# FFN1 by half blocks of 256 columns, and attention in six PSUM banks, in a three-layer kernel on eight cores

## The diff under test

FFN1's first seven blocks are taken as 14 halves of 256 outputs. A half needs four weight pieces of 8 chunks by 256 columns; for each piece TensorE goes over all eight tiles, so two tiles share a PSUM bank, 256 columns each. The weight ring is eight pieces, two halves. Evictions are of 256 columns, 112 instead of 56; the residual pieces have 12 buffers instead of four. The bands of the masked product stand in the middle and at the end of a half. The eighth block stays as it was in the attention stage, and its weights and FFN2's lie in the same ring as four pieces of 8 chunks by 512, made from two half-width loads. The attention stage uses six PSUM banks instead of four, and the squares for layer norm 3 are taken in two passes of 2,048 columns after the last addition of a tile, instead of eight of 512 between the GELUs. The first 3,072 columns and the last 512 of a row for the attention stage are loaded separately from the 512 of the seventh block. The host lays the quantized weights out to match. The core of the diff:

```diff
+GEN_MID = {}
+GEN_END = {}
 _s = 3
-for _ob in range(7):
-    for _p in range(4):
-        GEN_AFTER[_ob, _p] = list(range(_s, _s + GEN_N[_ob, _p]))
-        _s += GEN_N[_ob, _p]
+for _h in range(13):
+    GEN_MID[_h] = _s
+    GEN_END[_h] = list(range(_s + 1, _s + (3 if _h in (2, 5, 8) else 2)))
+    _s += 1 + len(GEN_END[_h])
...
+TAIL = {}
+for _k, _j in [("s", 0), ("s", 1), ("a", 0), ("s", 2), ("a", 1), ("s", 3), ("a", 2), ("s", 4),
+               ("a", 3), ("s", 5), ("a", 4), ("s", 6), ("s", 7), ("a", 5), ("a", 6), ("a", 7)]:
+    for _b in range(8 if _k == "a" else 1):
+        TAIL[_k, _j, _b] = len(TAIL)
...
+    xpc = [at(f"xpc{n}", 512, F32, 4, dyn + (32768 + 2048 * n if n < 8 else 22208 + 2048 * (n - 8)))
+           for n in range(NX)]
+    hrow1 = at("hrow1", 2 * D, BF16, 2, dyn + 32768)
...
+    def w1ch(m, cc):
+        o = (m % 8) * 2048 + cc * 256
+        return wring[:, o:o + 256]
+    def w2ch(d, cc):
+        o = (d % 4) * 4096 + cc * 512
         return wring[:, o:o + 512]
...
+    def tail_bank(i):
+        return psb[i % 6] if i % 6 < 4 else psg[i % 6 - 4]
...
+            for h in range(1, NH):
+                sz_load(h + 1)
+                q_load(4 * h + 4)
+                q_load(4 * h + 5)
+                if h == NH - 1:
+                    sz_load(NH + 1)
+                if h % 2 == 1 and h < NH - 1:
+                    for j in range(4):
+                        x_load(h // 2 + 1, j)
+                if h == NH - 1:
+                    row_load(0, 0)
+                    row_load(1, 0)
+                q_load(4 * h + 6)
+                q_load(4 * h + 7)
+                if h % 2 == 0:
+                    for j in range(4, NJ):
+                        x_load(h // 2, j)
...
+            def f1_open(h, k):
+                if h > 0:
+                    t.wait_ge(dv_f1, f1_bank_count(h - 1, k))
+                ob = h // 2
+                q = 32 * (ob % 4)
+                o = (ob // 4) * 512 + (h % 2) * 256
+                t.matmul(psb[k][:].rearrange("p (a o) -> p a o", o=256), halves_bf[q:q + 1, :],
+                         fb_bf[q:q + 1, o:o + 256].unsqueeze(1).to_broadcast([1, 2, 256]),
+                         start=True, stop=False)
+            def f1_chunks(h, g, j):
+                o = (j % 2) * 256
+                for cc in range(8):
+                    ins = t.matmul(psb[j // 2][:, o:o + 256], hTc(j, 8 * g + cc),
+                                   w1ch(4 * h + g, cc), start=False,
+                                   stop=(g == 3 and cc == 7 and j % 2 == 1))
+                if g == 3 and j % 2 == 1:
+                    ins.then_inc(pe_f1, 1)
+            def f1_half(h):
+                for g in range(4):
+                    t.wait_ge(dq, 4 * h + g + 1)
+                    for j in range(NJ):
+                        if g == 0:
+                            if h == 0:
+                                t.wait_ge(ev_d, 2 * j + 2)
+                                t.wait_ge(ev_a, 2 * j + 2)
+                            if j % 2 == 0:
+                                f1_open(h, j // 2)
+                        f1_chunks(h, g, j)
+                    if g == 1 and h in GEN_MID:
+                        gen(GEN_MID[h])
+                for S in GEN_END.get(h, []):
+                    gen(S)
...
+            def tail_open(key, brow, b, lrow):
+                i = TAIL[key]
+                if i >= 6:
+                    t.wait_ge(dv_tl, i - 5)
+                elif i < 4:
+                    t.wait_ge(dv_f1, f1_bank_count(NH - 1, i))
+                else:
+                    t.wait_ge(dv_gen, 32)
                 q = 32 * (b % 4)
-                t.matmul(psb[g % 4][:], lrow[q:q + 1, :],
+                t.matmul(tail_bank(i)[:], lrow[q:q + 1, :],
                          brow[q:q + 1, (b // 4) * 512:(b // 4) * 512 + 512],
                          start=True, stop=False)
...
+            def last_block(js, first=False, last=False):
+                for j in js:
+                    tail_open(("s", j, 0), fb_bf, 7, halves_bf)
+                for i in range(4):
+                    if first:
+                        t.wait_ge(dq, NP1 + 2 * i + 2)
+                    for j in js:
+                        for cc in range(8):
+                            ins = t.matmul(tail_bank(TAIL["s", j, 0])[:], hTc(j, 8 * i + cc),
+                                           w2ch(i, cc), start=False, stop=(i == 3 and cc == 7))
+                        if i == 3:
+                            ins.then_inc(pe_tl, 1)
+                    if last and i < 3:
+                        ins.then_inc(w_rel, 1)
...
+            for h in range(NH):
+                f1_half(h)
+            last_block((0,), first=True)
+            last_block((1,))
             t.wait_ge(at_ld, 16)
             attention(0)
             for j in range(1, 5):
-                slots("f1", 7, 7, (j + 1,), False, False)
+                last_block((j + 1,))
                 attention(j)
-            slots("f1", 7, 7, (6, 7), False, True)
+            last_block((6, 7), last=True)
...
                 v.wait_ge(dq_mul, m + 1)
-                if m >= WR:
-                    old, i = divmod(m - WR, 8)
-                    if i < 7:
-                        v.wait_ge(w_rel, 7 * old + i + 1)
+                if m < NP1:
+                    if m >= 8:
+                        v.wait_ge(pe_f1, 4 * (m // 4 - 1))
+                    w = wring[:, (m % 8) * 2048:(m % 8) * 2048 + 2048].rearrange(
+                        "p (c o) -> p c o", o=256)
+                else:
+                    d = (m - NP1) // 2
+                    if d < 4:
+                        v.wait_ge(pe_f1, 4 * (NH - 1 if d < 2 else NH))
+                    elif d % 4 < 3:
+                        v.wait_ge(w_rel, 3 * (d // 4 - 1) + d % 4 + 1)
+                    elif d == 7:
+                        v.wait_ge(pe_tl, TAIL["s", 7, 0] + 1)
                     else:
-                        v.wait_ge(pe_grp, GID[("f1", old, 7) if old < 8 else ("f2", old - 8, 7)] + 1)
-                w0 = (m % WR) * 2048
-                v.tensor_tensor(wring[:, w0:w0 + 2048].rearrange("p (c o) -> p c o", o=512), qf,
-                                z_sb[:].unsqueeze(1).to_broadcast([128, 4, 512]),
-                                op=ALU.add).then_inc(dq, 1)
+                        v.wait_ge(pe_f2, f2_count(d // 4 - 2, 7))
+                    w = wring[:, (d % 4) * 4096:(d % 4) * 4096 + 4096].rearrange(
+                        "p (c o) -> p c o", o=512)[:, :, half * 256:half * 256 + 256]
+                v.tensor_tensor(w, qf, rows(z_sb), op=ALU.add).then_inc(dq, 1)
...
+            def evict_f1(h):
+                for k in range(4):
+                    v.wait_ge(pe_f1, f1_bank_count(h, k))
+                    for j in (2 * k, 2 * k + 1):
+                        n = 8 * (h // 2) + j
+                        if h % 2 == 0:
+                            v.wait_ge(xp_ld[n % NX], 16 * (n // NX + 1))
+                        x = xpc[n % NX][:, (h % 2) * 256:(h % 2) * 256 + 256]
+                        o = (j % 2) * 256
+                        ins = v.scalar_tensor_tensor(
+                            x, psb[k][:, o:o + 256], 1.0, x, op0=ALU.mult, op1=ALU.add,
+                            accum_out=sums[:, 8 + 15 * j + h:9 + 15 * j + h])
+                    ins.then_inc(dv_f1, 1)
...
+                evict_f1(h - 1)
+                dequant(4 * h + 2)
+                for S in GEN_END.get(h - 1, []):
+                    mask_gen(S)
+                dequant(4 * h + 3)
+                if h in GEN_MID:
+                    mask_gen(GEN_MID[h])
+                dequant(4 * h + 4)
+                dequant(4 * h + 5)
+            evict_f1(NH - 1)
+            for m in range(NP1 + 2, NP1 + 8):
+                dequant(m)
+            evict_last(0)
...
+            def squares_f1(ob):
+                for j in range(NJ):
+                    s.wait_ge(dv_f1, f1_bank_count(2 * ob + 1, j // 2))
+                    if 8 * ob + j > 0:
+                        s.wait_ge(ac_sq1, 8 * ob + j)
+                    n = 8 * ob + j
+                    x = xpc[n % NX][:]
+                    s.activation(junk[:], x, AF.Square,
+                                 accum_out=sqs[:, 8 + 8 * j + ob:9 + 8 * j + ob]).then_inc(ac_sq1, 1)
                     s.dma_start(out=x1_d[j * 128:(j + 1) * 128, ob * 512:(ob + 1) * 512],
-                                in_=x).then_inc(st_x1[n % XR], 16)
-                else:
-                    x = row[:, (j % 3) * D + 3584:(j % 3) * D + D]
-                    s.activation(psg[0][:], x, AF.Square, accum_out=sq_col(2, j, ob)
-                                 ).then_inc(ac_sq, 1)
+                                in_=x).then_inc(st_x1[n % NX], 16)
...
+            def square_row(j):
+                s.wait_ge(dv_tl, TAIL["a", j, 7] + 1)
+                for i in range(2):
+                    if j + i > 0:
```

(142 more changed lines are left out.)

521 lines of the change are left out of this document (195 added, 326 removed).

## The program it belongs to

```python
def ffn(x):                                   # qweight: int32 [4096, 32, 128]
    w = qweight.astype(f32) * scales + scaled_zeros   # dequantized, one scale and zero per 128 inputs
    return x @ w.reshape(4096, 4096).T + bias
def attn(x):
    a = einsum('ds,td->st', w1, w2) * sparse_mask     # 4096 x 4096 masked, a narrow band
    return gelu(x @ a + b2)
x = x + 0.5 * ffn(layernorm(x))               # FFN1
x = x + attn(layernorm(x))                    # attention
x = x + 0.5 * ffn(layernorm(x))               # FFN2, the same weights
```

## Where the time went without the edit

| | |
|---|---|
| median of 3 runs | 1678.28 us (1669.69 to 1683.04) |
| profiled execution | 1658.11 us, span 1656.4 us |
| spans of the 8 cores | 1637.6 to 1656.4 us, granted TensorE clock 0.865 to 0.881 |
| PE busy (matmul) | 1300.3 us, 79% |
| DVE busy | 810.0 us, 49% |
| ACT busy | 223.4 us, 13% |
| chain that ended last | PE 44%, DMA 31%, DVE 13%, issue 6%, ACT 4% |
| DMA | 354.94 MB moved, mean 214 GB/s |

### One profiled run, no edit

One profiled execution on the slowest core, in us unless ns is written; L12 is line 12 of the kernel. 1 busy time (PEld: TensorE's weight loads), 2 busy tenths in 40 slices (PEclk: granted clock), 3 DMA queues, 4 the chain that ended last, 5 costly groups with the idle time before them and its releaser, 6 DMA issues.

```text
span 1656.4 us, 17471 instructions; the slowest of 8 cores (1637.6 to 1656.4 us)
## 1 busy us (share of the span) xinstructions
PE 1300.3 (79%) x6325; PEld 612.8 (37%) x6432; DVE 810.0 (49%) x779; ACT 223.4 (13%) x407; POOL 61.6 (4%) x117
## 2 busy tenths in 40 slices
PE   1126993985968949869689558888799979999999
PEld 1124541542533515325235224433334434444444
DVE  2446125245244252362443545545657786767651
ACT  4553000000100000000000036545000000000000
POOL 2000000000000100000000000000000000000000
PEclk9757996997978969969879858775889989999999
DMA  9998996895997978969967869966766777675751
GB/s 243 253 264 208 199 203 198 195 212 191 213 220 178 226 222 192 217 192 212 212 185 204 275 196 272 291 170 187 231 227 196 261 243 233 219 257 199 248 175 51
DMA packets 146323, 354.94 MB, mean 214 GB/s; under 512 B 75520, under 2 KB 80528, under 8 KB 118592
## 3 DMA queue, kind: packets, MB, share of 16 engines
q1 hardware_dynamic: 109824, 224.42, 44.2%
q0 software_dynamic: 13376, 77.88, 27.1%
q10 hardware_dynamic: 23040, 51.52, 8.3%
HBM read 353.57 MB, written 51.51 MB: 245 GB/s over the span
## 4 chain that ended last, share of the span: by engine, by line
PE 44%; DMA 31%; DVE 13%; issue 6%; ACT 4%; SPq 2%; DVEq 0%; ACTq 0%
PE psb L517 15%; DMA qring<-qw 13%; PE psb L583 9%; DMA x_d<-xpc 8%; DVE qring L656 6%; PE psg L537 6%; DMA xrow<-xp 5%; PE psg L583 4%; PE ptr L583 4%; DVE wring L667 4%; PE psb L551 3%; DMA hT<-hrow 2%; PE psb L500 2%; DMA row<-xn 1%; ACT hrow L875 1%
## 5 line engine op out<-in xcount | busy, mean ns | idle before, releaser
L517 PE MATMUL psb<-wring,hT 128*128 128x512 bf16 x1984 | 496.3, 408 | 165.4 <-DVE wring L667 158.5
L656 DVE TENSOR_TENSOR qring<-qring,s_sb 128x2048 f32<-128x2048 int32 x128 | 292.9, 2288 | 350.7 <-DMA qring<-qw 233.3
L517 PEld LDWEIGHTS psb<-wring,hT 128*128 128x128 bf16 x2048 | 205.3, 103 | 454.2 <-issue 251.5
L667 DVE TENSOR_TENSOR wring<-qring,z_sb 128x2048 bf16<-128x2048 f32 x128 | 293.5, 2293 | 22.2 <-DVE qring L656 21.3
L583 PE MATMUL psb<-wring,hT 128*128 128x512 bf16 x1004 | 243.1, 390 | 8.2 <-DVE wring L667 6.7
L537 PE MATMUL psg<-w2t,w1t 128*128 128x400 bf16 (+4 forms) x1408 | 179.6, 288 | 0.0
L583 PEld LDWEIGHTS psb<-wring,hT 128*128 128x128 bf16 x1024 | 99.0, 99 | 133.7 <-issue 23.9
L537 PEld LDWEIGHTS psg<-w2t,w1t 128*128 128x128 bf16 x1408 | 125.1, 99 | 54.6 <-issue 3.7
L899 ACT ACTIVATE junk<-xpc 128x512 bf16<-128x512 f32 x56 | 35.3, 630 | 719.5 <-DVE xpc L732 716.9
L583 PE MATMUL psg<-wring,hT 128*128 128x512 bf16 x500 | 122.1, 381 | 0.5
L583 PE MATMUL ptr<-wring,hT 128*128 128x512 bf16 x501 | 120.7, 379 | 0.6 <-issue 0.2
(11 more groups left out here) (56 smaller groups left out, 460.2 us busy)
## 6 DMA issues: line engine op xcount, KB each, us to landing
qring<-qw SPq DMA_DIRECT2D x128, 1024.0 KB, 7.0
w1t<-w POOLq DMA_DIRECT2D x32, 1024.0 KB, 20.9
w2t<-w POOLq DMA_DIRECT2D x32, 1024.0 KB, 13.1
xrow<-xp SPq DMA_DIRECT2D x8, 2048.0 KB, 29.8
x_d<-row ACTq DMA_DIRECT2D x8, 2048.0 KB, 7.7
ypc<-x_d SPq DMA_DIRECT2D x64, 256.0 KB, 7.7
y_out<-ypc ACTq DMA_DIRECT2D x64, 256.0 KB, 6.9
xpc<-xn SPq DMA_DIRECT2D x56, 256.0 KB, 12.9
```

Of the source, the lines that this page charges most:

```text
L517: ins = t.matmul(psb[gs[k] % 4][:], hTc(j, c), wch(m, c % 4), start=False, stop=(c == NC - 1))
L656: v.tensor_tensor(qf, qi, s_sb[:].unsqueeze(1).to_broadcast([128, 4, 512]), op=ALU.mult).then_inc(dq_mul, 1)
L667: v.tensor_tensor(wring[:, w0:w0 + 2048].rearrange("p (c o) -> p c o", o=512), qf, z_sb[:].unsqueeze(1).to_broadcast([128, 4, 512]), op=AL ...
```

## Measured

The kernel now needs 1.3% more time.

The changed kernel took 1697.58 us (median of 17 runs, 1679.44 to 1767.2) against 1673.46 us for the kernel before (17 runs): a ratio of 1.0127 (95% interval 1.0096 to 1.0158), some 21 us slower. The profiled execution took 1686.72 us, its slowest core 1684.2 us (cores 1650.8 to 1684.2).

What follows compares the result with a forecast made beforehand. The prediction took DMA transfers, 95 us per FFN1 block, as the next bound after the dequantization wait. It summed 1678 - 91 (six FFN1 blocks) - 15 (attention) = 1572 us, 8 in 10 between 1515 and 1620.

Steps and rivals of the forecast that it cites:

- 91 us less in six FFN1 blocks: Six steady FFN1 blocks: each falls from 110.2 us to 95 us, saving 15.2 us x 6 = 91 us.
- a few us, hidden behind the next tiles: Attention stage: later whole-row squares lengthen the last tiles' normalization by a few us, hidden behind the next tiles.
- 95 us per block is reachable: FFN1 blocks: 0.86 x 110.2 = 95 us of transfers each, reachable since DMA engines stay full for 70 us early on.
- the transfers are the next limit: FFN1 blocks: DMA engines, busy 0.86 of the time, come next, so the full 31 us per block isn't saved.
- the estimate of 79 us for PE's work: One FFN1 block: matmuls 55.4 us, four mask products 21.8, bias openings about 2, together 79 us.
- halving the matmuls: FFN1: should cost PE little; a product cut into 64 matmuls takes 5.49 us, against 5.41 for 32.
- The burst: FFN1: first tile pair waits for eight dequantized pieces, 158.5 us of PE idle; half blocks should remove most of it.
- The six banks' 15 us: Attention: six banks instead of four relieve openings' wait on VectorE's additions, 19.5 us of idle; 15 us counted as saved.
- The burst of dequantization before the last block stays: Before the last (eighth) FFN1 block: the burst of dequantization remains as it was, with no saving counted.
- The prediction's way to the other side: Blocks stay at 110 us; later squares and six dequantizations add 2 to 4 us per tile: about 1700 us; slower chance 0.04.

## Review

### Why the prediction was wrong

The prediction was 1572 us from 1678: 91 us less in six FFN1 blocks, 15 less in attention. Measured was 1697.6 us against 1673.5, a time 1.27% longer than before. In the profiled runs the stages differ by -16 us in FFN1's seven blocks, +11 between them and the first attention matmul, +39 in attention, -12 in FFN2 and +2 at the start. So FFN1 missed its forecast by some 75 us and attention by some 54.

**The main cause of the slower time is the attention stage, 214.9 us instead of 176.1, where stores of finished rows now fall into the transpositions that TensorE waits for.** ScalarE's queue stores a finished row (2 MB), and SyncE's queue transposes the normalized second-next tile. In the kernel before, the next store was issued 9.4 us or more behind that transposition, which landed in 10.0 to 14.1 us (four on each of eight cores). In the changed kernel 23 of 32 such stores came 5.3 to 8.0 us behind, and their transpositions landed in 14.5 to 34.7 us; one issued at 988.57 us landed after 27 us, with a row store issued at 994.87. PE's wait for transposed tiles in this stage went from 0 to 23.0 us, mean of the cores. With a sixteenth of each store, the order unchanged, the longest transposition took 14.4 us instead of 34.7, that wait was 1.7 us and the stage 189.0 us, and the kernel took 0.9897 of the kernel before instead of 1.0127. Holding the stores back until a transposition had landed did not help (214.5 us): the overlap moved to the other transposition. On the page "DMA: Bandwidth & Descriptors", section "Queues, rings and completion order", the Trainium skill says that a DMA's completion write lands only after every earlier write of that DMA engine, across its queues. By this rule a transposition that finishes beside a long store would be reported late, and the trace agrees in so far as the transpositions of 27.0 and 34.7 us landed 0.6 and 0.7 us behind the stores beside them. Whether the data itself came late no run here shows.

**The step "a few us, hidden behind the next tiles" failed.** So the prediction had put the squares that the change moves behind a tile's last addition: it counted their own time, and not what their delay moves onto the same DMA engines. At the first tile (medians of the cores) the transposition was issued 14.4 us behind the row store ahead of it instead of 11.2, and the next store 21.9 us behind that store instead of 22.9, so the two came within 7.5 us of each other instead of 11.0. The late squares lie on the way to the transposition, but no run isolates their share. With the squares put back early, whole stores and six banks kept, the distance was 8.5 us, the longest transposition 17.1 us and the stage 193.7 us, and its two runs took 1658.3 and 1663.4 us, below the kernel before (1668.6 at the lowest); but that run also moved the buffers by 192 bytes, and an undisturbed transposition in it was 1.2 us shorter (5.5 us against 6.6 to 6.7 in all other traces). For 16 of them that is up to 19 of its 21 us, an estimate from these numbers that takes all of them to lie on the path.

**The step "95 us per block is reachable" failed.** That the transfers are the next limit was right. Packet times of 16 engines add up to 659 us over the seven blocks of the slowest core, 94 a block, as the prediction had it; but the blocks took 727 us on it, a share of 0.91, where the prediction took 1.00 from a stretch of 70 us ahead of FFN1. The mean block went from 106.9 us only to 104.6 (mean of the cores). With three quarters of the w1 and w2 loads left out the seven blocks fell to 571 us, 81.6 each, with PE always busy; so the estimate of 79 us for PE's work was good, halving the matmuls cost next to nothing, and the loads left out make the difference of 161 us. The demand is also uneven. To have all bands ready earlier, the change puts 27 of them into the first six blocks instead of 24; the third block needs 122 us of packet time and took 131 us, and the seventh, with two bands left, has 49 us of it in 68. A saving in the seventh block can't be given to the third. That the bands' placement costs time was read from the trace, not tried.

**The order on SyncE's queue** is a smaller part: the pieces of the input that VectorE adds for tiles 4 to 7 stand behind a weight load that starts only when they are already needed, and VectorE waited up to 20.6 us for them. Asked for earlier, the seven blocks took 708.8 us instead of 732.2, and the ratio to the kernel before went from 1.0127 to 1.003.

**The burst was real, and its removal worth something**: with light w1 and w2 loads the order of before took 644.1 us for seven blocks, the half blocks 571.0, a gain of 73 us. With the full loads the same change gained 16, because the wait for dequantized pieces (158.5 us before, 17.0 after) came back as waits for evictions (79.8) and w1 (33.4), which transfers hold up.

**The six banks' 15 us did not come.** The prediction wanted them from PE's wait for VectorE's additions at the openings of the attention stage. On the mean of the cores that wait grew from 20.4 to 36.2 us; it was 31.7 us with thin stores and 33.4 with the squares early. What the six banks and the split row loads do alone was not tried, and why this wait grew no run shows. Of the 39 us, 13 remain with thin stores, and this wait, 11 us longer than before, is where they are. Some 6 of the 39 us lie in the cut between the stages: FFN2's first matmul came 24.8 us ahead of the landing of the last transposition before and 18.4 us after, and FFN2 is shorter by as much.

**"The burst of dequantization before the last block stays"** was too mild: it got 11 us longer. Six of the eight pieces are made after the seventh block, and their loads meet the row loads, the attention matrix and eight stores; one took 30 us. As rows of the chain in the kernel with the change (start us, length us, what):

```profile
877.70 30.34 DMA qring<-qw
...
912.96 5.55 DMA qring<-qw
...
923.44 4.75 DMA qring<-qw
```

FFN2's 12 us less were not forecast. Half of them are that cut; for the rest, the change makes four of its first pieces before layer norm 3 is done instead of three, but no run isolates it.

The prediction's way to the other side ended at about 1700 us, with 0.04 for a time slower by over 1%. That the measured time lies there is in part luck: it wanted blocks that gain nothing and 2 to 4 us more for each of eight tiles from late squares and six dequantizations, while the blocks gained a little and the stages behind them lost 50 us, 26 of them where stores meet transpositions.

### What to carry to other kernels

Before counting a saved wait, add up the packet time of all queues in that stage and per block: a share of 0.9, as here, left only the rest, and work moved out of one block must find room in another. When an operation on a side engine is moved later, look at what it triggers: here a transposition and a row store that came 3.5 us closer to each other cost 26 of the stage's 39 us, as the run with small stores shows. A wait on one transfer can be another transfer's doing, so test it by making the other one small, not by delaying it. And when a test resizes a buffer, every buffer behind it moves: compare the undisturbed times too, before a gain is credited to the rest of the edit.

### What the runs showed of the hardware

A transposition of a 128 by 4,096 bf16 tile landed in 6.7 to 14.4 us beside row loads and small stores, and in up to 34.7 us when a 2 MB store from another queue ran with it; that store took 26.3 us at the longest instead of 6.3. In the kernel before, with no row store under way, one took 26.0 us beside loads of rows and weights. Undisturbed it took 5.5 us in the run whose buffers lay 192 bytes further on, and 6.6 to 6.7 us in the seven others. 256-column matmuls each with their own weight load ran at 109 ns, no slower per column than 512-column ones (10.74 us for 49, 219 ns). With PE never idle the granted clock was 1.00 (2.4 GHz) in FFN1's windows, against 0.84 to 0.85 in the middle blocks of the kernel before, where PE was busy 70 to 79% of the time.
